# Graph layers on one core: unit rows transposed by DMA, fused weights computed amid the preparation

### What does this kernel compute?

```python
def _L0_gnn_ref(h, adj, W):
    Wh = h @ W.T
    norms = jnp.linalg.norm(Wh, axis=1, keepdims=True)
    sim = Wh @ Wh.T / (norms * norms.T + EPS)
    mask = (adj > 0) | jnp.eye(N, dtype=bool)
    alpha = jax.nn.softmax(jnp.where(mask, sim, -jnp.inf), axis=1)
    return alpha @ Wh

def _L1_gnn_ref(x, adj, W_self, b_self, W_nb, b_nb, W_comb, b_comb):
    mask = (adj > 0).astype(x.dtype)
    agg = mask @ x / jnp.maximum(jnp.sum(mask, axis=1, keepdims=True), 1.0)
    combined = jnp.concatenate([x @ W_self + b_self, agg @ W_nb + b_nb], axis=-1)
    return jax.nn.relu(combined @ W_comb + b_comb)

x = _layernorm(x + _L0_gnn_ref(x, adj, L0_gnn_W))
x = _layernorm(x + _L1_gnn_ref(x, adj, ...))
```

### Which lines change?

The buffer `unit` becomes two buffers, one for even and one for odd groups, with the columns laid out in blocks of 128. The second lies in a half of `exps_split` that the preparation did not use. `transpose_unit` on TensorE and `keep_unit` on ScalarE are gone. SyncE issues four DMA transposes for each group, from SBUF to SBUF, straight into `similar`. The weights are fused after group 4, into PSUM banks 6 and 7, and ScalarE copies them there; the sum for the bias stays at the end.

```diff
--- before.py
+++ after.py
@@ -117,7 +117,9 @@
         mirror_flat = mirror_in[:, :, :, :, :].rearrange("p b k h n -> p (b k h n)")
         xT = [m.bitcast(f32).rearrange("p (t k n) -> p t k n", t=SUB, k=KD)
               for m in (mask_flat[:, 0:4 * SW], mirror_flat[:, 0:4 * SW])]
-        unit = mask_flat[:, 4 * SW:8 * SW].bitcast(f16).rearrange("p (h t d) -> p h t d", h=2, t=SUB)
+        unit = [u.rearrange("p (h k t n) -> p h k t n", h=2, k=KD, t=SUB) for u in (
+            mask_flat[:, 4 * SW:8 * SW].bitcast(f16),
+            exps_split[:, 1, :, :, :, :].rearrange("p k t h n -> p (k t h n)"))]
         x_stage = [stage[:, :, :], mirror_flat[:, 4 * SW:8 * SW].bitcast(f32).rearrange("p (t d) -> p t d", d=D)]
         mask16 = mask_flat.bitcast(f16).rearrange("p (b w) -> p b w", w=SW)
 
@@ -149,12 +151,13 @@
         staged = [sem("staged0"), sem("staged1")]
         pool_step = sem("pool_step")
         w_t, w_tc = sem("w_transposed"), sem("w_copied")
-        bc_done, fused, fused_copied = sem("bias_columns"), sem("weights_fused"), sem("fused_copied")
+        bc_done, fused, bias_summed, fused_copied = (
+            sem("bias_columns"), sem("weights_fused"), sem("bias_summed"), sem("fused_copied"))
         xt_done, xt_copied = sem("x_transposed"), sem("x_copied")
         wh_done, wh_copied, sq_done = sem("wh_done"), sem("wh_copied"), sem("squares_done")
         n2_done, rn_done = sem("norm2_done"), sem("rnorm_done")
         unit_hi, unit_done = sem("unit_high"), sem("unit_done")
-        ut_done, ut_copied = sem("unit_transposed"), sem("unit_copied")
+        unit_moved = [sem("unit_moved0"), sem("unit_moved1")]
         top_done, max_done, max_laid, max_spread, all_max, scale_done, vscale_done = (
             sem("row_max_done"), sem("max_done"), sem("max_on_diagonal"), sem("max_spread"), sem("all_max"),
             sem("scale_done"), sem("vscale_done"))
@@ -285,6 +288,15 @@
                 sp.dma_start_transpose(words[:, tile // SUB, :, tile % SUB * P:(tile % SUB + 1) * P],
                                        row_words[:, tile % 2, :]).then_inc(words_in[tile % 2], 16)
 
+            def move_unit(g):
+
+                sp.wait_ge(unit_done, g + 1)
+                for h in range(2):
+                    for k in range(KD):
+                        sp.dma_start_transpose(
+                            similar[:, h, k, g * SW:(g + 1) * SW].rearrange("p (t n) -> p t n", n=P),
+                            unit[g % 2][:, h, k, :, :].rearrange("p t n -> p (t n)")).then_inc(unit_moved[g % 2], 16)
+
             stage_x(0, 0)
             stage_x(1, 1)
             load_adj(0, 0)
@@ -294,9 +306,15 @@
                 next_adj((g - 2) // 2, g % 2)
                 if g % 2:
                     move_words((g - 3) // 2)
-            for r in range(2):
-                next_adj(NS // 2 - 1, r)
+                if g >= 4:
+                    move_unit(g - 4)
+            move_unit(NS - 4)
+            next_adj(SUB - 1, 0)
+            move_unit(NS - 3)
+            next_adj(SUB - 1, 1)
+            move_unit(NS - 2)
             move_words(SUB - 1)
+            move_unit(NS - 1)
 
             def load_mirror(s, c, k):
 
@@ -437,19 +455,6 @@
                                                 w0T[:, k, :], start=(k == 0), stop=(k == KD - 1))
                 last.then_inc(wh_done, 1)
 
-            def transpose_unit(g):
-
-                pe.wait_ge(unit_done, g + 1)
-                since(pe, ut_copied, g)
-                dst = ps_flat[:, 3072:4096].bitcast(f16)
-                for h in range(2):
-                    for k in range(KD):
-                        for t in range(SUB):
-                            at = (h * KD + k) * SW + t * P
-                            last = nc.tensor.transpose(dst[:, at:at + P], unit[:, h, t, k * P:(k + 1) * P],
-                                                       ident16[:])
-                last.then_inc(ut_done, 1)
-
             transpose_x(0, 0)
             project(0, 0)
             pe.wait_ge(w_in, 16 * 2)
@@ -464,30 +469,33 @@
                     g = 2 * i + 1 + odd
                     transpose_x(g + 1, odd)
                     project(g, 1 - odd)
-                    transpose_unit(g - 1)
+
+            def fuse_weights():
+
+                pe.wait_ge(wc_in, 16 * 6)
+                for i, wT in enumerate((wselfT, wnbT)):
+                    for kd in range(KD):
+                        for km in range(KD):
+                            last = nc.tensor.matmul(
+                                ps[:, 6 + i, kd * D:(kd + 1) * D], wT[:, km, kd * P:(kd + 1) * P],
+                                wcomb_in[:, KD * i + km, :], start=(km == 0), stop=(km == KD - 1))
+                last.then_inc(fused, 1)
 
             for i in range(NS // 2 - 1):
                 two_groups(i)
+                if i == 1:
+                    fuse_weights()
             project(NS - 1, 1)
-            transpose_unit(NS - 2)
 
             pe.wait_ge(max_laid, 1)
             pe.wait_ge(wh_copied, NS)
             nc.tensor.matmul(ps[:, 5, 0:P], ones32[:], diag_max[:], start=True, stop=True).then_inc(max_spread, 1)
 
-            pe.wait_ge(wc_in, 16 * 6)
             pe.wait_ge(bc_done, 1)
-            for i, wT in enumerate((wselfT, wnbT)):
-                for kd in range(KD):
-                    for km in range(KD):
-                        nc.tensor.matmul(ps[:, 2 + i, kd * D:(kd + 1) * D], wT[:, km, kd * P:(kd + 1) * P],
-                                         wcomb_in[:, KD * i + km, :], start=(km == 0), stop=(km == KD - 1))
             for k in range(2 * KD):
                 last = nc.tensor.matmul(ps[:, 4, 0:D], bcast[:, k, :], wcomb_in[:, k, :],
                                         start=(k == 0), stop=(k == 2 * KD - 1))
-            last.then_inc(fused, 1)
-
-            transpose_unit(NS - 1)
+            last.then_inc(bias_summed, 1)
 
             def similarities(s, c, k):
 
@@ -543,7 +551,8 @@
             def attention_tile(s):
 
                 if s == 0:
-                    pe.wait_ge(ut_copied, NS)
+                    for odd in range(2):
+                        pe.wait_ge(unit_moved[odd], 16 * 2 * KD * (NS // 2))
                 for c in range(NC):
                     for q in range(UNITS):
                         if s == 0 and c == 0 and q == 1:
@@ -676,12 +685,6 @@
                 nc.scalar.copy(Wh[:, ds(g * SUB, SUB), :],
                                wh_ps[odd].rearrange("p (t d) -> p t d", d=D)).then_inc(wh_copied, 1)
 
-            def keep_unit(g):
-                act.wait_ge(ut_done, g + 1)
-                nc.scalar.copy(similar[:, :, :, ds(g * SW, SW)].rearrange("p h k n -> p (h k) n"),
-                               ps_flat[:, 3072:4096].bitcast(f16).rearrange("p (a n) -> p a n", a=2 * KD)).then_inc(
-                                   ut_copied, 1)
-
             def take_signs(tile, r):
 
                 act.wait_ge(adj_ready[r], 16 * (tile + 1))
@@ -700,14 +703,12 @@
                     g = 2 * i + 1 + odd
                     take_signs(i + odd, 1 - odd)
                     keep_wh(g, 1 - odd)
-                    keep_unit(g - 1)
+                if i == 1:
+                    act.wait_ge(fused, 1)
+                    nc.scalar.copy(M1[:, :, :], ps[:, 6, :].rearrange("p (k d) -> p k d", k=KD))
+                    nc.scalar.copy(M2[:, :, :], ps[:, 7, :].rearrange("p (k d) -> p k d", k=KD)).then_inc(fused_copied, 1)
             take_signs(SUB - 1, 1)
             keep_wh(NS - 1, 1)
-            keep_unit(NS - 2)
-            act.wait_ge(fused, 1)
-            nc.scalar.copy(M1[:, :, :], ps[:, 2, :].rearrange("p (k d) -> p k d", k=KD))
-            nc.scalar.copy(M2[:, :, :], ps[:, 3, :].rearrange("p (k d) -> p k d", k=KD)).then_inc(fused_copied, 1)
-            keep_unit(NS - 1)
             def high_values(k):
 
                 for _, g in value_groups(k):
@@ -827,16 +828,17 @@
 
                 dve.wait_ge(rn_done, g + 1)
                 dve.wait_ge(wh_copied, g + 1)
-                since(dve, ut_done, g)
+                if g >= 2:
+                    dve.wait_ge(unit_moved[g % 2], 16 * 2 * KD * (g // 2))
                 for t in range(SUB):
-                    row = Wh[:, ds(g * SUB + t, 1), :].rearrange("p o d -> p (o d)")
-                    last = nc.vector.tensor_scalar(unit[:, 0, t, :], row, rnorm[:, t:t + 1], None, ALU.mult)
+                    row = Wh[:, g * SUB + t, :].rearrange("p (k n) -> p k n", k=KD)
+                    last = nc.vector.tensor_scalar(unit[g % 2][:, 0, :, t, :], row, rnorm[:, t:t + 1], None, ALU.mult)
                 last.then_inc(unit_hi, 1)
                 dve.wait_ge(unit_hi, g + 1)
                 for t in range(SUB):
-                    row = Wh[:, ds(g * SUB + t, 1), :].rearrange("p o d -> p (o d)")
-                    last = nc.vector.scalar_tensor_tensor(unit[:, 1, t, :], row, rnorm[:, t:t + 1],
```

(6 more changed lines are left out.)

### What did one profiled run look like?

The page is one execution under the profiler, slowest core; times in us unless marked ns, Lnnn a source line. Parts: engine busy times, 40 slices in busy tenths (PEclk is TensorE's granted clock), DMA queues, the critical chain, the costliest instruction groups (busy, mean ns, idle before and its releaser), DMA issues.

```text
span 903.9 us, 16040 instructions
## 1 busy us (share of the span) xinstructions
PE 860.1 (95%) x5830; PEld 575.6 (64%) x5830; DVE 615.9 (68%) x1638; ACT 356.9 (39%) x408; POOL 29.2 (3%) x43
## 2 busy tenths in 40 slices
PE   6887999999999999989999999899999999999995
PEld 5663666666667767767777778786555555555553
DVE  2776967786697687787797887897454454454554
ACT  3997767555655546445454442022101100100100
POOL 1110000000000000000000000000000000000000
PEclk9998999999999999999999999999999999999998
DMA  7751899876688798889999999980000000000000
GB/s 268 252 206 52 260 337 306 234 222 201 191 216 229 194 230 243 233 228 228 257 257 262 252 247 193 173 160 1 1 24 0 24 23 0 23 23 0 23 23 23
DMA packets 210569, 142.75 MB, mean 158 GB/s; under 512 B 131280, under 2 KB 202320, under 8 KB 202320
## 3 DMA queue, kind: packets, MB, share of 16 engines
q1 hardware_dynamic: 208448, 140.54, 59.6%
q10 hardware_dynamic: 2064, 1.44, 0.5%
HBM read 76.94 MB, written 33.55 MB: 122 GB/s over the span
## 4 chain that ended last, share of the span: by engine, by line
issue 88%; DVE 3%; PE 3%; ACT 3%; DMA 1%; POOL 1%; SPq 0%; POOLq 0%; DVEq 0%; ACTq 0%
PE ps L436 1%; DMA exps_split<-in_x_dram 1%; DVE values L918 1%; ACT edges L691 1%; ACT square_junk L673 1%; ACT similar L681 1%; PE ps L483 1%; DVE exps_split L949 1%; PE ps L502 0%; DMA Ph<-in_L_gnn_W_dram 0%; PE ps L425 0%; DVE mask L838 0%; DVE Ph L973 0%; SPq L285 0%; DVE Pl L973 0%
## 5 line engine op out<-in xcount | busy, mean ns | idle before, releaser
L525 PE MATMUL ps<-values,Ph 128*128 128x257 f16 x1024 | 280.7, 274 | 10.5 <-DVE mixed L990 10.5
L527 PE MATMUL ps<-values,Ph 128*128 128x256 f16 x1024 | 281.5, 275 | 0.0
L529 PE MATMUL ps<-values,Pl 128*128 128x257 f16 x1024 | 279.7, 273 | 0.0
L570 PE MATMUL ps<-mask,values 128*128 128x512 f16 x1024 | 224.9, 379 | 0.4 <-DVE mask L867 0.4
L502 PE MATMUL ps<-similar 128*128 128x512 f16 x864 | 202.4, 383 | 5.5 <-DVE exps_split L949 3.5
L570 PEld LDWEIGHTS ps<-mask,values 128*128 128x128 f16 (+1 forms) x1024 | 99.7, 98 | 116.4 <-DVE mask L867 0.9
L867 DVE TENSOR_SCALAR mask<-words 128x512 uint16<-128x512 uint16 (+1 forms) x512 | 126.7, 288 | 52.6 <-PE ps L570 51.8
L728 ACT ACTIVATE ps<-ps,exp_bias 128x1024 f32<-128x1024 f32 (+1 forms) x80 | 80.1, 1001 | 203.6 <-PE ps L502 203.6
L949 DVE TENSOR_TENSOR exps_split<-ps,exps_split 128x1024 f16<-128x1024 f32 (+1 forms) x80 | 89.2, 1115 | 89.7 <-ACT exps_split L737 89.3
L502 PEld LDWEIGHTS ps<-similar 128*128 128x128 f16 x864 | 84.7, 98 | 94.2 <-DVE exps_split L949 4.7
L691 ACT ACTIVATE edges<-adj_in,minus_half 128x2048 uint8<-128x2048 int32 x64 | 128.5, 2009 | 24.0 <-DMA adj_in<-in_adj_dram 24.0
(11 more groups left out here) (109 smaller groups left out, 527.9 us busy)
## 6 DMA issues: line engine op xcount, KB each, us to landing
adj_in<-in_adj_dram SPq DMA_DIRECT2D x64, 1024.0 KB, 5.9
kept_exps<-exps_split SPq DMA_DIRECT2D x112, 256.0 KB, 3.0
X<-in_x_dram SPq DMA_DIRECT2D x4, 1024.0 KB, 9.2
out_dram<-similar SPq DMA_DIRECT2D x8, 512.0 KB, 2.9
exps_split<-in_x_dram SPq DMA_DIRECT2D x4, 512.0 KB, 4.5
mirror_in<-in_x_dram SPq DMA_DIRECT2D x4, 512.0 KB, 6.6
mirror_in<-kept_exps SPq DMA_TRANSPOSE x112, 4.3
mixed<-in_L_gnn_W_comb_dram ACTq DMA_DIRECT2D x1, 512.0 KB, 13.3
```

What stands on the lines that cost most here:

```text
L525: nc.tensor.matmul(out_ps[:, t, 0:D + 1], hi, row[:, 0:D + 1], start=first and kk == 0, stop=False, skip_group_check=True)
L527: nc.tensor.matmul(out_ps[:, t, 0:D], hi, row[:, LOW:LOW + D], start=False, stop=False, skip_group_check=True)
L529: last = nc.tensor.matmul(out_ps[:, t, 0:D + 1], lo, row[:, 0:D + 1], start=False, stop=end and kk == 1, skip_group_check=True)
L570: last = nc.tensor.matmul(ps[:, k, :], x1s[:, ds(jb, 1), at:at + P].rearrange("p o n -> p (o n)"), mask16[:, b, :], start=first and b == 0 ...
```

### What were the times without the change?

| | before |
|---|---|
| median of three runs | 904.53 us |
| the profiled execution's own time | 905.65 us |
| its span | 903.9 us |
| TensorE busy | 860.1 us, 95% |
| VectorE busy | 615.9 us, 68% |
| ScalarE busy | 356.9 us, 39% |
| TensorE busy, 20 to 70 us | 41.72 of 50 us |
| ScalarE busy, 20 to 70 us | 44.40 of 50 us |
| VectorE busy, 20 to 70 us | 38.90 of 50 us |

### What happened to the run time?

Run time went up by 2.7%.

The changed kernel takes 930.74 us (median of 4 runs, 923.78 to 931.79); the kernel before took 904.71 us beside it (4 runs, 903.93 to 906.52). The ratio is 1.0269, with a 95% interval of 1.0230 to 1.0307 (it is taken over the runs, and is not the quotient of the two medians, 1.0288): the change makes the kernel slower by 2.7%.

The account below looks back on a forecast made before the run. Bound by a loop through four queues (VectorE, SyncE, TensorE, VectorE): rounds +15 to +20 us, end +5, less 10 saved, taken as 10 to 18 later; 904.5 + 15.5 = 920 us, 8 in 10 between 907 and 934.

Parts of the forecast that it names:

- The price of an issue: On SyncE's one queue, issuing each of the 32 DMA transposes takes 1.25 us whatever it carries, 4.9 us a group.
- The round of two groups: In the preparation, two groups together take about 21 us where they took 13: +15 to +20 us.
- The end: Before the attention, four more issues and a landing, some 8 us, replace a transpose and copy of 3 us: +5.
- The credit of 10 us: Ahead of the attention, some 6 us saved from ScalarE's copies and about 4 us from fusing taken out of the end.
- The delay: Behind the attention's start TensorE is soon full, so a start 10 to 18 us later reaches the end nearly whole.
- The way to the other side: The moves hide in SyncE's waits; 10 us relief and 5 us tail give about 900 us; faster by over 0.2%: 0.13.

### Why the prediction had the direction and the range right, and its credit wrong

| kernel | attention begins | span | time, ratio to before |
|---|---|---|---|
| before | 74.4 us | 903.9 us | 904.71 us |
| the change | 98.7 | 929.8 | 930.74, 1.0269 |
| the change, weights fused at the end | 96.2 | 921.6 | 926.51, 1.0247 |
| the change, a buffer for each group | 89.4 | 914.3 | 917.10, 1.0168 |
| the change, one transpose a group | 87.2 | 916.9 | 915.59, 1.0121 |
| the change, one transpose and own buffers | 81.6 | 911.5 | 911.99, 1.0081 |
| the same, weights fused at the end | 76.2 | 905.0 | 908.21, 1.0046 |
| before, weights fused early | 78.4 | 906.0 | 908.64, 1.0052 |

Start and span are those of one profiled execution, the time is the median of several; the profiled execution of the change with the weights fused at the end was the fastest of its four (923.43 us).

The main cause: the four transposes of each group are issued one after another on SyncE's one queue, 45.8 us for the eight groups, ahead of the loads of x and of the words that the next groups wait for, and VectorE may not split a group before the move two groups back has landed, 25.7 us of waiting. With one transpose a group and the same bytes the kernel took 915.6 us, with a buffer for each group 917.1 us, and with both 912.0 us, against 930.7 us with the change and 905.9 us for the kernel before beside those three.

- **The price of an issue held, where little stood ahead of it.** The prediction took 1.25 us for each transpose, whatever it carried, from transposes later in the kernel. The 32 took 1.27 to 1.30 us in the median, and one of 512 KB took 1.39 us. Behind the loads of x and of the adjacency matrix it did not hold: one transpose then occupied the queue for 6 to 7 us, and for the first group four took hardly longer (7.15 us) than one of the same bytes (6.98 us).
- **The round of two groups held.** The prediction said that an odd group's move stands behind words that are packed only after an even group's split, and that a round with two moves takes about 21 us instead of 13. The words were issued 18.0, 21.3 and 25.3 us apart, and 13.0, 12.4 and 17.7 us in the kernel before. Only the second stretch holds two moves; the first holds one, and the third four, of which three and a landing are on the chain of waits. In all the rounds became 21.5 us longer, a little more than the 15 to 20 us forecast.
- **The end was cheaper than forecast.** Four more issues and a landing in place of a transpose and a copy were to cost 5 us, less the fusing. From the last issue of words to the attention it took 7.7 us instead of 5.1, that is 2.6 us more.
- **The credit of 10 us failed.** The prediction subtracted 6 us for ScalarE's copies, of which it found the last on the chain, and 4 us for the fusing taken from the end. The work did go (ScalarE was busy 14 us less), but the traces have it off the path: with the moves in the loop the chain of waits holds nothing of ScalarE's between 20.4 us and the attention, ScalarE waited 20 us for TensorE's projections, and TensorE waited 12.0 us for the norms and 11.5 us for the last move. The fusing fits into these waits at the end, so taking it from there gave nothing: with it put back the kernel took 926.5 us, a ratio of 1.0247 against 1.0269, which the intervals don't part, and the stretch from the last words to the attention took 7.6 us as without it. The kernel before with the early fusing alone, and two waits for shared PSUM banks that the change doesn't have, took 908.6 us, slower by 0.2 to 0.8%. No run put ScalarE's copies back, so that part is read from the traces alone. Without the credit the prediction's own terms, 15 to 20 us for the rounds and 5 us for the end, say 20 to 25 us, and the attention came 24.3 us late. That credit is about what lies between the 920 us forecast and the 930.7 us measured. That the rest fits so well is in part luck: the rounds cost more than their term and the end less. The sum had a slip too: the terms give 10 to 15 us, where it said 10 to 18 and went on with 15.5.
- **The delay reached the end.** A later start of 24.3 us made the span 25.9 us longer. In each of the seven kernels below the first row of the table the two agree within 5 us.
- **The way to the other side did not come.** The prediction's strongest rival was that the moves hide in waits that SyncE has anyway, ending at 900 us. With the waits for a buffer taken away and 32 issues left, SyncE's queue was full from 58.7 to 88.2 us, and the kernel was still slower by 1.25 to 2.1%.

Moving 4 MB through the DMA engines was not the main cause: the same bytes in eight transposes instead of 32 took 15 us less. The Trainium skill, in "DMA: Bandwidth & Descriptors", section "Latency and other measured facts", gives a DMA transpose an effective 261 GB/s where a middle dimension is not contiguous and about 350 to 400 GB/s in the contiguous case. Here each transpose wrote one contiguous run in every partition, and while it ran the DMA engines moved 280 to 294 GB/s, in pieces of 128 KB as of 512 KB, so, if this is the page's contiguous case, the trace does not bear out its figure; the measured one decides: the data of a group need about 2 us (0.52 MB at 290 GB/s), and the four issues 5.2 us.

The bytes can still be what is left once issues and buffers are cheap. These are stretches of the preparation in the kernel before, in the changed kernel, and in the one with one transpose a group and own buffers: start and end, length, busy us of TensorE's matmuls and weight loads, VectorE, ScalarE and GpSimd, then the granted clock, the DMA engines' mean busy share and GB/s:

```profile
30.00:62.00 32.00, 27.36 (x207) 23.27 (x208) 23.99 (x63) 31.22 (x63) 5.03 (x5) 1.00 0.68 232
```

```profile
30.00:93.00 63.00, 32.33 (x139) 26.77 (x138) 30.59 (x84) 27.25 (x68) 7.49 (x8) 0.80 0.81 194
```

```profile
30.00:78.00 48.00, 31.19 (x141) 25.62 (x139) 34.21 (x87) 28.97 (x69) 7.50 (x8) 0.84 1.02 255
```

The share is 0.81 with the change and 1.02 with one transpose and own buffers: there the DMA engines have no time left. No run took bytes away, so this is argued and not shown.

The clock played a small part. In the stretch from 80 to 100 us of the changed kernel, in which TensorE was busy 5.5 us of 20, the granted clock was 0.50, the level of 1.2 GHz. The first half of it, in the columns of the rows above:

```profile
80.00:90.00 10.00, 4.21 (x10) 2.95 (x10) 6.53 (x21) 0.00 (x0) 1.75 (x2) 0.50 1.05 267
```

The first 12 matmuls of the attention took 4.65 us, where they had taken 4.46 us before, so this is worth 0.2 us there; all that was lost behind the start of the attention is 1.6 us.

What stays open: with one transpose a group, own buffers and the weights fused at the end 0.5% is left, and how it divides between the bytes, the place of the moves behind the loads and the later setting of the ones was not tried. Nor were the moves issued from another queue, or behind the loads of x, which would part the price of the issues from their place. In the profiled executions of the two kernels with the fusing put back the first words were issued 2 to 3 us earlier than in the kernels that they are compared with, as the 16 matmuls of the first projection took 379 ns there and 634 ns in the others, for a reason that was not found. So what these kernels save can't all be put down to the fusing.

### What carries over to other kernels?

Price a DMA by its issue as well as by its bytes, and write down what stands behind it in the same queue: four transposes of 128 KB took 6.3 us from first issue to landing, one of 512 KB 3.7 us. A buffer that is filled by a compute engine and emptied by a DMA needs enough copies to cover issue and landing, or the DMA's latency enters the loop of that engine. Relief counts only if the relieved engine is still on the path after the change: give no credit for what was on the chain before until the new chain has been drawn.

### What did the runs show of the hardware that had not been expected?

The shortest time to issue a DMA transpose hardly depends on its size: 1.17 us for the 64 KB of words, 1.27 us for 128 KB, 1.39 us for 512 KB. One of 512 KB took 6.98 us directly behind loads of 0.5 MB and 1 MB. The likely reading is that a wait for room in the queue is booked as issue, and that a long issue is a sign of what stands ahead of it and not of the instruction itself. This is read from the place of these long issues alone; no run took the loads away.
